# Expert layers summed in PSUM with the third layer stationary, and the first group's gating inside the last attention batch

**Profile.** How to read it: one execution, slowest core, us unless ns; L and a number is a source line. 1 busy time by engine, 2 the same in 40 slices (tenths; PEclk the granted TensorE clock), 3 DMA queues, 4 the chain that set the end, 5 groups by cost and what they waited for, 6 DMA issues and landing times.

```text
span 1165.3 us, 30716 instructions
## 1 busy us (share of the span) xinstructions
PE 1100.4 (94%) x11415; PEld 558.4 (48%) x11415; DVE 575.0 (49%) x1821; ACT 893.0 (77%) x1369; POOL 131.5 (11%) x215
## 2 busy tenths in 40 slices
PE   7879999947999999999999999999999995999997
PEld 3547766633334444444444444444444442777775
DVE  7999999987221221312213113122131122788886
ACT  4657665747888989989899899899998994556654
POOL 1253566632000000000000000000000000000000
PEclk9999999979999999999999999999999997999999
DMA  4578999950321312212213122122131200000000
GB/s 159 181 273 320 415 397 395 371 232 1 89 81 57 111 57 74 93 56 85 82 56 112 56 81 86 56 94 73 59 109 56 81 31 2 1 15 7 7 15 15
DMA packets 32319, 132.23 MB, mean 113 GB/s; under 512 B 4384, under 2 KB 11532, under 8 KB 32140
## 3 DMA queue, kind: packets, MB, share of 16 engines
q1 hardware_dynamic: 32268, 131.62, 31.3%
HBM read 78.00 MB, written 53.61 MB: 113 GB/s over the span
## 4 chain that ended last, share of the span: by engine, by line
PE 74%; POOL 10%; issue 8%; DVE 6%; ACT 1%; POOLq 0%; DMA 0%; DVEq 0%; SPq 0%; ACTq 0%
PE ps L626 30%; PE ps L640 27%; PE ps L779 5%; PE ps L767 4%; PE ps L772 4%; POOL x_all L1058 4%; POOL arena L1049 3%; POOL x_all L1049 3%; PE ps L622 1%; PE ps L760 1%; PE ps L745 1%; DVE arena L1103 0%; DVE arena L1363 0%; PE ps L556 0%; POOLq L1048 0%
## 5 line engine op out<-in xcount | busy, mean ns | idle before, releaser
L968 ACT ACTIVATE arena<-ps 128x400 f32<-128x400 f32 (+4 forms) x864 | 610.1, 761 | 66.2 <-PE ps L626 37.2
L626 PE MATMUL ps<-arena 32*128 32x400 f32 (+1 forms) x3072 | 383.3, 544 | 1.0 <-issue 0.7
L640 PE MATMUL ps<-arena 128*18 128x200 f32 x6144 | 337.0, 336 | 3.5 <-issue 3.2
L640 PEld LDWEIGHTS ps<-arena 128*18 128x18 f32 x6144 | 142.2, 97 | 265.5 <-issue 118.9
L1414 DVE COPY arena<-ps 128x400 f32<-128x400 f32 x32 | 18.4, 574 | 379.1 <-PE ps L640 379.1
L626 PEld LDWEIGHTS ps<-arena 32*128 32x128 f32 (+1 forms) x3072 | 126.6, 177 | 131.7 <-ACT arena L968 104.0
L540 PEld LDWEIGHTS ps<-wv_s,arena 128*128 128x128 f32 (+1 forms) x768 | 88.9, 188 | 22.6 <-DMA arena<-ctxT_dram 10.0
L540 PE MATMUL ps<-wv_s,arena 128*128 128x128 f32 (+1 forms) x768 | 97.1, 280 | 2.1 <-DMA arena<-ctxT_dram 2.0
L545 PE MATMUL ps<-arena,wk_s 128*128 128x482 f32 (+1 forms) x192 | 85.1, 578 | 0.0
L1616 DVE SCALAR_TENSOR_TENSOR arena<-ps,arena 100x128 f32<-100x128 f32 x256 | 71.7, 343 | 23.5 <-PE ps L779 21.5
L779 PEld LDWEIGHTS ps<-arena 128*100 128x100 f32 x512 | 62.6, 167 | 17.9 <-issue 9.7
(11 more groups left out here) (170 smaller groups left out, 948.1 us busy)
## 6 DMA issues: line engine op xcount, KB each, us to landing
arena<-v_d SPq DMA_DIRECT2D x30, 864.0 KB, 4.5
arena<-ctxT_dram SPq DMA_DIRECT2D x32, 722.0 KB, 8.8
arena<-k_d SPq DMA_DIRECT2D x30, 722.0 KB, 4.1
v_d<-arena SPq DMA_DIRECT2D x22, 864.0 KB, 10.3
k_d<-arena SPq DMA_DIRECT2D x22, 722.0 KB, 11.1
v_d<-x_all SPq DMA_DIRECT2D x10, 864.0 KB, 11.5
k_d<-x_all SPq DMA_DIRECT2D x10, 722.0 KB, 12.3
arena<-xT_b_dram SPq DMA_DIRECT2D x1, 1600.0 KB, 9.7
```

The source lines that it names most:

```text
L626: return nc.tensor.matmul(ps[0:m, bank, 0:4 * T], kT[u][lo:lo + 32, t * 128:t * 128 + m], qbd[u][lo:lo + 32, :, :], start=True, stop=True)
L640: last = nc.tensor.matmul(ps[32 * j:32 * j + 2 * VW, ACC, un * 200:un * 200 + 200], vst[u][0:m, t, c:c + 2 * VW], pexp[t % 3][0:m, o:o + 200],
L968: nc.scalar.activation(pexp[t % 3][0:m, 4 * T * lo:4 * T * hi].rearrange("p (a n) -> p a n", a=hi - lo), ps[0:m, bank:bank + hi - lo, 0:4 ...
```

**Starting point.**

- time, median of 3 runs: 1166.17 us (1164.77 to 1166.95)
- the profiled execution: time, span: 1167.11 us, 1165.3 us
- granted TensorE clock over the span, mean: 0.975 of full
- TensorE matmul busy: 1100.4 us, 94%
- ScalarE busy: 893.0 us, 77%
- VectorE busy: 575.0 us, 49%
- attention's last score tile starts (L626): 968.79 us
- last attention output matmul (L622): 979.55 us
- first expert matmul of the main run (L767): 988.37 us
- the last layer-three matmuls start, the last store is issued: 1155.33 us, 1162.20 us
- 1055 to 1077 us: TensorE, VectorE, ScalarE busy of 22.00: 21.97, 18.86, 13.19 us

**Reference program.**

```python
probs = softmax(x @ gate_w.T + gate_b)
_, topi = top_k(probs, 2)
cw = einsum('bske,bsk->bse', one_hot(topi, 8), probs[..., :2])   # 8 weights of a token, 2 of them not zero
for e in range(8):
    h = relu(x @ w1[e] + b1[e])
    h = relu(h @ w2[e] + b2[e])
    h = h @ w3[e] + b3[e]
    out = out + cw[..., e:e + 1] * h
x = layernorm(x + out)
```

**Patch.**

- Layer three holds its 128x128 weights stationary and streams all 400 tokens, once for an expert; the eight experts and the bias term b3 (one matmul of 8 rows) accumulate in one PSUM bank, channels first.
- The weight of a token is applied ahead of layer three: VectorE multiplies h2 by it. For that the weights are needed on all 128 partitions: SyncE stores them to DRAM (`cw_d`) and loads them back broadcast (`cwb`, 128 x 3,200 floats, for each group).
- At the end of a group VectorE adds the residual, TensorE transposes four 128x100 blocks back, VectorE takes the statistics from PSUM, and ScalarE, not VectorE, writes the normalised tokens.
- Group 0 is normalised during the attention of the last batch; its transposes, logits and weights use three more entries of the score ring ("lent" banks), after tiles 2, 4 and 10. The score bound is worked out there too, and its flag is read before the last output matmul. A copy of this work stands in the branch that recomputes attention.
- The loops over pairs of groups are written out, and so are the last two batches of attention.

```diff
-            def layer3(g, u, e):
-                pe.wait_ge(h2_ready, g * E + e + 1)
-                pe.wait_ge(h3_used, g * E + e - 1 + 2)
-                for b in range(G):
-                    last = nc.tensor.matmul(ps[0:T, 6 + e % 2, b * C:(b + 1) * C], h2[e % 2][:, b * T:(b + 1) * T],
-                                            wexp[2][:, e, :], start=True, stop=True)
-                last.then_inc(h3_posted, 1)
+            def layer3(i):
+                g, e = i // E, i % E
+                y = ps[:, 6 + g % 2, 0:GT]
+                if e == 0:
+                    pe.wait_ge(cwT_ready, g + 1)
+                    ...
+                    nc.tensor.matmul(y, b3_s[:, :], cwT[g % 2][:, :], start=True, stop=False)
+                pe.wait_ge(h2_scaled, i + 1)
+                nc.tensor.matmul(y, wexp[2][:, e, :], h2[i % 3][:, :], start=False, stop=(e == E - 1)
+                                 ).then_inc(h3_posted, 1)
+            def tokens_last(g):
+                pe.wait_ge(yT_ready, g + 1)
                 for b in range(G):
+                    last = nc.tensor.transpose(ps[0:T, 6 + g % 2, b * C:(b + 1) * C], yT[g % 2][:, b * T:(b + 1) * T],
+                                               ident[:])
+                last.then_inc(y_posted, 1)
+            for i in range(NI + 3):                      # TensorE; NI = 64 experts of all groups
+                if i < NI:
+                    layer1(i)
+                if 1 <= i <= NI:
+                    layer2(i - 1)
+                if i >= 3:
+                    layer3(i - 3)
+                for n in range(1, NG):
+                    at = i - prepared_at(n)              # prepared_at(n) = 8 * (n - 1) - 4, 0 for n = 1
+                    if at == 8:
+                        weights_first(n)                 # waits for cw_ready
+                ...                                      # at 3: transposed(n), at 5: logits(n)
+                if i >= E + 4 and i % E == 4:
+                    tokens_last(i // E - 1)
+            def scale(i):                                # VectorE
+                g = i // E
+                dve.wait_ge(h2_ready, i + 1)
+                if i % E == 0:
+                    dve.wait_ge(cwb_in, 16 * (g + 1))
+                V.tensor_tensor(h2[i % 3][:, :], h2[i % 3][:, :], cwb[g % 2][:, i % E, :], ALU.mult).then_inc(h2_scaled, 1)
+            for i in range(NI + 2):                      # VectorE
+                ...                                      # at 4: copy_x2T(n), at 9: copy_cwT(n)
+                if i >= 2:
+                    scale(i - 2)
+                for n in range(1, NG):
+                    at = i - prepared_at(n)
+                    ...                                  # at 0: first_stats, 2: normalise, 6: shift_logits
+                    if at == 7:
+                        top_two(n)                       # waits for gate_exp
+                    if at == 8:
+                        gate_weights(n)                  # gives cw_ready
+                if i >= E + 3 and i % E == 3:
+                    add_residual(i // E - 1)
+                if i >= E + 5 and i % E == 5:
+                    last_stats(i // E - 1)
+                if i >= E + 6 and i % E == 6:
+                    last_shift(i // E - 1)
+            def spread_weights(g):                       # SyncE
+                sp.wait_ge(cwT_ready, g + 1)
+                sp.dma_start(cw_d[g], cwT[g % 2][:, :]).then_inc(cw_out, 16)
+                sp.wait_ge(cw_out, 16 * (g + 1))
+                if g >= 2:
+                    sp.wait_ge(h2_scaled, E * (g - 1))
+                load_weights(g).then_inc(cwb_in, 16)     # cw_d[g] broadcast to [128, E * GT]
             for t in (KT - 2, KT - 1):                   # TensorE, end of attention
                 pv_tile(B - 1, 1, t)
-            pe.wait_ge(kbound_ready, B)
-            nc.tensor.matmul(ps[0:H, 0, 0:B], headsel[:], kbound[:, :], start=True, stop=True).then_inc(bound_posted, 1)
-            pe.wait_ge(bound_taken, 1)
-            nc.tensor.transpose(ps[0:1, 0, 64:64 + H], top_bound[:, :], ident[0:H, 0:H]).then_inc(bound_posted, 1)
-            post_out(B - 1, 2)
-
             pe.wait_ge(flag_ready, 1)
             redo = pe.value_load(flags[0:1, 1:2], min_val=0, max_val=1)
+            post_out(B - 1, ACC)
                 # TensorE, attention(b): after tile t of the last batch
+                    if t == X2T_AT:                      # 2
+                        bank_free(b, e)
+                        transposed(0, e % BANKS)
+                    if t == LOGITS_AT:                   # 4
+                        bank_free(b, e)
+                        ...                              # the first matmul of the score bound
+                        logits(0, e % BANKS)
+                    if t == CWT_AT:                      # 10
+                        bank_free(b, e)
+                        ...                              # the second one
+                        weights_first(0, e % BANKS)
```

More of the change, by code:

```diff
@@ L117, with entry, lent_entry, exps_of @@
 assert RING_LEN % BANKS == 0
[L120 to L130, removed]
+LENT = (T_OUT,)
+X2T_AT, LOGITS_AT, CWT_AT = 2, 4, 10
+LENT_LAST = (X2T_AT, LOGITS_AT, T_OUT, CWT_AT)
+STD_AT, GATE_AT = 9, 6
+def entry(t, g, lent=LENT):
+    return 4 * t + g + sum(t > e for e in lent)
+def lent_entry(t, lent=LENT):
+    return entry(t, 3, lent) + 1
+def exps_of(t, lent=LENT):
+    first = entry(t, 0, lent) % BANKS
     if first in (0, 1, 2, 3, 6):
@@ L293, in build @@
                            for k in (C, C, E, E))
-        x2T, h1, h2 = ([view(carve(GT), GT) for _ in range(2)] for _ in range(3))
+        x2T, h2 = ([view(carve(GT), GT) for _ in range(3)] for _ in range(2))
+        h1, yT = ([view(carve(GT), GT) for _ in range(2)] for _ in range(2))
         cwT = [view(carve(GT), GT, rows=E) for _ in range(2)]
@@ L298, in build @@
         sm3 = view(carve(128), 128, rows=T)
+        cwb = [view(carve(E * GT), E * GT).rearrange("p (e n) -> p e n", e=E) for _ in range(2)]
         ps = ctx.enter_context(nc.psum_tensor("ps", [128, 8, 512], F32))
@@ L514, in _ @@
                                  v_d[bass.ds(b, 1)].rearrange("o p n -> (o p) n")).then_inc(g_in, 16)
[L516 to L522, removed]
+                sp.wait_ge(again, 11)
+                sp.wait_ge(cwb_in, 16)
+                sp.dma_start(cw_d[0], cwT[0][:, :]).then_inc(again, 16)
+                sp.wait_ge(again, 27)
+                load_weights(0).then_inc(again, 16)
+            spread_weights(1)
+            for g in range(NG):
+                if g + 2 < NG:
+                    spread_weights(g + 2)
+                sp.wait_ge(out_ready, g + 1)
+                sp.dma_start(out[g * G:(g + 1) * G].rearrange("b t n -> t b n"), fin[g % 2][:, :, :]
+                             ).then_inc(out_stored[g % 2], 16)
             for u in range(2):
-                sp.wait_ge(out_stored[u], 16 * (NG // 2 + 1))
+                sp.wait_ge(out_stored[u], 16 * (NG // 2))
         @block.tensor
@@ L659, in post_out, with turn_tokens, gate_logits @@
                 cross_out(bank).then_inc(out_posted, 1)
-            def bank_free(b, e):
-                first = isinstance(b, int) and b == 0
-                if e >= BANKS:
-                    if e - BANKS == OUT_ENTRY:
+            def turn_tokens(g, bank):
+                for b in range(G):
+                    last = nc.tensor.transpose(ps[:, bank, b * T:(b + 1) * T], x2[g % 2][:, b, :], ident[0:T, 0:T])
+                return last
+            def gate_logits(g, bank):
+                for b in range(G):
+                    last = nc.tensor.matmul(ps[0:T, bank, b * E:(b + 1) * E], x2T[g % 3][:, b * T:(b + 1) * T], gw_s[:],
+                                            start=True, stop=True)
+                return last
@@ new lines, in turn_weights, with transposed, logits @@
+            def turn_weights(g, bank):
+                for b in range(G):
+                    last = nc.tensor.transpose(ps[0:E, bank, 64 + b * T:64 + (b + 1) * T], cw[g % 2][:, b, :],
+                                               ident[0:T, 0:T])
+                return last
+            def transposed(g, bank=0):
+                pe.wait_ge(x2_ready, g + 1)
+                turn_tokens(g, bank).then_inc(x2T_posted, 1)
+            def logits(g, bank=1):
+                pe.wait_ge(x2T_ready, g + 1)
+                if g:
+                    pe.wait_ge(cwT_ready, g)
+                gate_logits(g, bank).then_inc(logits_posted, 1)
@@ L666, in bank_free, with weights_first @@
+            def weights_first(g, bank=1):
+                pe.wait_ge(cw_ready, g + 1)
+                turn_weights(g, bank).then_inc(cwT_posted, 1)
+            def bank_free(b, e):
+                first, final = (isinstance(b, int) and b == k for k in (0, B - 1))
+                lent, freed = (LENT_LAST, FREED_BY_LAST) if final else (LENT, FREED_BY)
+                p = e - BANKS
```

(154 more changed lines are left out.)

373 lines of the change are left out of this document (177 added, 196 removed).

**After the run.** Change in run time: -0.27%.

The changed kernel takes 1164.0 us (median of 11 runs, 1159.12 to 1169.52) against 1167.04 us for the kernel before on the same chips: ratio 0.9973, 95% interval 0.996 to 0.9985. That is 3 us faster, 1.0 us outside the upper end of the range given. The profiled execution took 1162.9 us, its span is 1160.9 us, 4.4 us less than before.

The account below looks back on a forecast made before the run. The expert part was taken as bound by TensorE, behind a serial stretch in which TensorE mostly waits. The terms 7 - 3 + 15 - 7 - 0.5 gave 11.5 us gained, 1154.5 us, range 1143 to 1163 us.

Parts of the forecast that it names:

- attention takes over group 0's work for 3 us: Last attention batches: transposes, logits and two ScalarE table changes added while TensorE is saturated, 3 us lost.
- The gap, 7 us gained by the forecast: Last attention output to first expert matmul: 8.8 us falls to about 1.8 with group 0 prepared earlier, 7 us gained.
- 15 less 7 us: Expert part: 15 us gained if TensorE never waits, 7 us lost to its waits for gate weights.
- 0.5 for the tail: End of the kernel: residual, transposes, statistics and writing on ScalarE take 0.5 us longer.
- the four items: Expert part: layer three 13.5 us and bias 3 gained, transposes back 4 lost, fewer small matmuls about 2 gained.
- the bias at 0.3 us for each of eight groups: Expert part: the bias goes from about 1.0 to 0.7 us a group, 3 us gained in all.
- Layer three fell to 0.67 us as said: Expert part: layer three goes from 0.88 us to layer one's 0.67, 13.5 us gained over 64 experts.
- a wait of 1.0: Expert part: TensorE waits 1.0 us for gate weights in each of seven groups, 7 us lost.
- the 2.0 us that the forecast gave each step: Expert part: the new order gives each part of VectorE's 3.3 us of gate work a step of 2.0 us.
- a danger for group 0: Start of experts: group 0's broadcast weights arrive some microseconds after its first scaling; part of the 1168 us case.
- The other side: Expert part: waits of 3 us a group and late group 0 weights give back all gain, 1168 us; slower had chance 0.07.

**Why the prediction was wrong.**

It forecast 1154.5 us, 11.5 us less than before, with 1143 to 1163 us as the range; measured were 1164.0 us, 3 us less (ratio 0.9973). The direction was right, the size was not.

**The main cause.** Three stops of TensorE that the sum had too small or not at all, each with a stretch at half clock behind it (granted clock 0.53 to 0.57), took back most of the gain. Taking matmul work from the expert part and the gap behind attention brought 10.7 us by the trace, and attention gave back 6.7 of them. With the three stops taken away together (group 0's square root left out, the recomputing branch left out, group 1 not waiting for its weights) the kernel took 1151.5 us, ratio 0.9865; so they cost 12.6 us. Singly they gave 4.4, 6.4 and 2.1 us. By the trace the forecast missed 3.7 us in attention, 2.7 in the gap and 1.1 in the expert part.

**The step that failed: attention takes over group 0's work for 3 us.** The last attention output came 6.3 us later (979.55 to 985.86 us), and the last three stretches between outputs took 6.7 us more. The early work itself cost more than that, 7.8 us in the stretch that holds most of it (21.06 to 28.89 us) and about 0.5 in the next; the stop at the loop's end, which moved, made one stretch 3.5 us longer and is gone from the last, which became 4.6 us shorter. The term put transposes, logits and two table changes at 3 us in all, with no wait of TensorE behind them. The added matmuls cost about 2.4 us. But the square root in group 0's normalising takes ScalarE away for 2.9 us (two table loads of 1.28 us and the root), in a stage in which it was busy for 38.2 of 42.2 us in the kernel before. TensorE then waited 1.92 us, and in the 7.3 us behind the wait the granted clock was 0.53, that is mostly 1.2 GHz. With only this root left out, TensorE neither waited nor lost its clock there, the stretch between two outputs fell from 28.9 to 23.0 us, and the kernel took 1158.3 us, ratio 0.9935. The Trainium skill, page "ScalarE: Activation LUTs", section "What ACT_TABLE_LOAD costs", gives about 1283 ns for the load, and the trace agrees (1.28 us); it adds a drain of about 1380 ns, which these rows don't have: the exponential starts 0.01 us after the load ends, and the measurement decides. The stretch paid 5.9 us, twice what ScalarE was away; the whole kernel paid 4.4 us by the ratios.

**The gap, 7 us gained by the forecast, 4.3 measured.** The forecast left 1.8 us between the last output and the first expert matmul; it was 4.5. The chain of VectorE that had filled the gap was indeed gone. Behind it stood the jump over the body of the recomputing branch, at which TensorE stood for 4.05 us. In the kernel before, TensorE waited 5.14 us for VectorE's normalising at this place, so a jump of that length would not have shown. With the branch left out the gap was 0.3 us, the first matmuls ran at 2.4 GHz, and the kernel took 1158.6 us, ratio 0.9918. That the stop is a fetch of code rests on the packets that the instruction queues moved in its window, seven with the branch and none without.

**The expert part, 15 less 7 us and 0.5 for the tail by the forecast, 6.4 measured from the first expert to the end.** Nearly right in sum by luck, since both terms were wrong. The 15 us were rounded up: the four items come to 14.5, and the bias at 0.3 us for each of eight groups to 2.4, not 3. Layer three fell to 0.67 us as said. A group shrank by 1.4 us, where the forecast had 1.9 less a wait of 1.0: the bias still takes 0.87 us (1.04 before), and the wait for gate weights is 0.27 us in most groups. A likely reason for the short wait, not tested, is that the step of the order with the bias in it takes 3.1 us (1060.39 to 1063.47), not the 2.0 us that the forecast gave each step. What the forecast named only as a danger for group 0, weights that arrive too late, came true for group 1 and is in no term of the sum: its gating starts with the expert part instead of four steps ahead, the weights need 1.4 us to DRAM and 6.3 us back, and TensorE waited 2.0 us and ran on at half clock. With group 1 scaled by group 0's weights, which were there already, this part was 4.0 us shorter and the kernel took 1161.5 us; 1.7 us of that were lost again in the gap, where the jump then took 5.71 us.

**The written-out loop** was not in the sum. It moved the stop at the end of the loop over batches from the end of attention (3.22 us) into its busy stage (1.47 us, and then about 4 us at half clock). In the kernel before, writing out the last two batches alone made no difference that can be measured (ratio 1.0006, 0.9988 to 1.0025).

**The other side** (gate weights waited for 3 us in each group, those of group 0 late, 1168 us) did not come, because group 0 was ready early. With its gating put back behind attention, its weights did come late: TensorE waited 4.37 us for them, and the kernel took 1172.1 us, ratio 1.0046.

**What to carry to other kernels.**

Work that moves off an idle stretch into a saturated one costs more than its own time: a detour of 2.9 us on the second busiest engine cost its stretch 5.9 us, of which 1.9 were the wait and about 3.4 the lowered clock (an estimate: 7.3 us at 0.53 of full). Look for what the removed chain had been hiding, here a jump over a long branch, before the whole gap is counted as gained. Where data takes a way through DRAM, reckon the first use of each buffer by itself, since the rhythm of the later groups says nothing of the first two.

**What the runs showed of the hardware.**

- TensorE's clock fell to 1.2 GHz behind waits as short as 1.5 to 2.0 us. Behind the loop it ran at full clock for 2.1 us after a wait of 1.47 us, and only then at half clock for about 4 us (933.2 to 937.3 us, granted clock 0.59); behind ScalarE's detour it came back at half clock after 1.92 us and stayed so for over 7 us.
- It did not always fall. With the branch left out, TensorE waited 2.17 us for group 1's weights, and the granted clock behind was 1.00 (1019.1 to 1023.2 us); with only the root left out, it waited 2.47 us at the same place, and it was 0.50 behind (1015.8 to 1020.0 us). So one stop of a given length has no one price.
```profile
1019.12 0.94 PE L827 MATMUL ps<-arena 128*128 128x400 f32 x2 [2.17 <-DVE arena L1670]
```
- Leaving the loop stopped TensorE for 1.47 to 2.10 us in the midst of attention, in all seven kernels whose loop ends two batches early, although the traces show nothing that it waited for. With the half clock behind it, the stretch between outputs that holds this stop took 24.6 to 26.8 us, 21.15 us without it.
- The jump over the branch's body cost 4.05 and 4.23 us with one broadcast of 1.6 MB under way, and 5.71 us with two.
- A way through DRAM took 7.8 us from the end of the copy to the first use: 1.37 us for 12.5 KB out, 6.27 us for 1.6 MB back onto 128 partitions.
